# Swapping the halves of q and k for the rotation: a shuffle on VectorE in place of two DMAs

## The diff under test

The two DMAs on SyncE go. VectorE permutes the partitions itself, with one `stream_shuffle` for each tile ahead of its `qsin`, into a `qswap` that has one buffer now. The shuffle permutes within each group of 32 partitions, that is within a head, so it can exchange the first and second half: the columns of Wq and Wk are no longer put in pairs on the host, and the tables of cos and sin follow that order. ScalarE's silu waits for the shuffle of the tile two before it where it waited for the DMA. SyncE's queue reaches its loads of expert weights without the waits of the swaps.

```diff
-PAIRED = [i // 2 + (HD // 2) * (i % 2) for i in range(HD)]
+SWAP = [(i + HD // 2) % HD for i in range(HD)]
...
-    ang = np.arange(SEQ, dtype=f)[None, :] * theta[p % HD // 2][:, None]
+    ang = np.arange(SEQ, dtype=f)[None, :] * theta[p % (HD // 2)][:, None]
     put("cos", np.cos(ang))
-    put("sin", np.sin(ang) * np.where(p % 2 == 0, -1, 1)[:, None].astype(f))
+    put("sin", np.sin(ang) * np.where(p % HD < HD // 2, -1, 1)[:, None].astype(f))
...
-        qswap = sb("qswap", [P, 2, SEQ], F32, a)
+        qswap = sb("qswap", [P, SEQ], F32, a)
...
-            def swap(r, u):
-                wait(sp, "qs_ready", r, u + 1)
-                apart(sp)
-                wait(sp, "sin_done", r, u - 1)
-                apart(sp)
-                for a_ in range(2):
-                    sp.dma_start(qswap[a_:P:2, u % 2, :], qs[1 - a_:P:2, u % 2, :]).then_inc(S(f"swap_in{u % 2}"), 16)
...
-                for u in range(2 * NG):
-                    swap(row, u)
                 wait(sp, "raw_max", row, 0)
-                apart(sp)
...
             def silu_qk(r, u):
                 filled(act, r, "qk", u)
-                wait(act, f"swap_in{u % 2}", r, 32 * (u // 2))
+                wait(act, "swap_done", r, u - 1)
                 wait(act, "cos_done", r, u - 1)
...
                 def rotate(u):
-                    wait(dve, f"swap_in{u % 2}", row, 32 * (u // 2 + 1))
+                    wait(dve, "qs_ready", row, u + 1)
+                    apart(dve)
+                    dve.stream_shuffle(qswap[:, :], qs[:, u % 2, :], SWAP).then_inc(S("swap_done"), 1)
+                    wait(dve, "swap_done", row, u + 1)
                     wait(dve, "qk_ready", row, u)
-                    dve.tensor_tensor(qsin[:, :], qswap[:, u % 2, :], T("sin"), ALU.mult).then_inc(S("sin_done"), 1)
+                    dve.tensor_tensor(qsin[:, :], qswap[:, :], T("sin"), ALU.mult).then_inc(S("sin_done"), 1)
...
-    def paired(w):
-        return np.asarray(w).reshape(DM, NH, HD)[:, :, PAIRED].reshape(DM, DM)
-
...
-        x=np.asarray(L0_attn_x).reshape(NTOK, DM), wq=paired(L0_attn_Wq), wk=paired(L0_attn_Wk), wv=L0_attn_Wv, wo=L0_attn_Wo,
+        x=np.asarray(L0_attn_x).reshape(NTOK, DM), wq=L0_attn_Wq, wk=L0_attn_Wk, wv=L0_attn_Wv, wo=L0_attn_Wo,
```

More of the change, by code:

```diff
@@ L324, in build @@
                 chosen_ready=1, ranks_ready=1, rank_read=1, slots_ready=1, rows_sent=1,
-                qs_ready=2 * NG, swap_in0=32 * NG, swap_in1=32 * NG, sin_done=2 * NG, cos_done=2 * NG, qk_ready=2 * NG,
+                qs_ready=2 * NG, swap_done=2 * NG, sin_done=2 * NG, cos_done=2 * NG, qk_ready=2 * NG,
                 v_ready=TPB, sig_ready=NG, kd_ready=TPB - 1, probs_ready=TPB * HQ, qd_ready=TPB - 1,
@@ L495, in _ @@
         def _(sp):
-            credit(sp, [f"x_in{j}" for j in range(TPB)] + ["xT_out", "o_out0", "o_out1", "raw_in", "swap_in0", "swap_in1"])
+            credit(sp, [f"x_in{j}" for j in range(TPB)] + ["xT_out", "o_out0", "o_out1", "raw_in"])
             def load_x(r, j):
@@ L1077, in _ @@
             credit(dve, ["stat_done", "mv_ready", "xs_ready", "xTl_ready", "logits_ready", "max_ready",
-                         "delta_ready", "route", "chosen_ready", "rank_read", "slots_ready",
+                         "delta_ready", "route", "chosen_ready", "rank_read", "slots_ready", "swap_done",
                          "sin_done", "qk_ready", "kd_ready", "probs_ready", "og_ready", "kv_masked",
```

## The computation

```python
def _lrpe_rotate(x):
    b, n, h, d = x.shape
    half = d // 2
    theta = BASE ** (-2.0 * jnp.arange(half, dtype=jnp.float32) / d)
    ang = jnp.arange(n, dtype=jnp.float32)[:, None] * theta[None, :]
    cos = jnp.cos(ang)[None, :, None, :]
    sin = jnp.sin(ang)[None, :, None, :]
    x1, x2 = (x[..., :half], x[..., half:])
    return jnp.concatenate([x1 * cos - x2 * sin, x1 * sin + x2 * cos], axis=-1)
...
q = _lrpe_rotate(jax.nn.silu(q))
k = _lrpe_rotate(jax.nn.silu(k))
o = _lightning_attn(q, k, v, log_lam).reshape(b, n, d)
gate = x @ Wg1 @ Wg2
o = _gated_group_rmsnorm(o, gate, norm_weight)
return o @ Wo
...
x = x + s * g
```

## Baseline

| | us |
|---|---|
| median of three runs | 1381.87 (1381.01 to 1384.85) |
| the profiled execution, its own time | 1381.01 |
| its span in the trace | 1379.3 |
| VectorE busy | 885.5 (64%) |
| TensorE matmuls busy | 1051.4 (76%) |
| GpSimd busy | 716.6 (52%) |
| ScalarE busy | 396.4 (29%) |

### One profiled run, no edit

One profiled execution on the slowest core, in us unless ns is written; L12 is line 12 of the kernel. 1 busy time (PEld: TensorE's weight loads), 2 busy tenths in 40 slices (PEclk: granted clock), 3 DMA queues, 4 the chain that ended last, 5 costly groups with the idle time before them and its releaser, 6 DMA issues.

```text
span 1379.3 us, 28045 instructions
## 1 busy us (share of the span) xinstructions
PE 1051.4 (76%) x7700; PEld 657.2 (48%) x7701; DVE 885.5 (64%) x1808; ACT 396.4 (29%) x826; POOL 716.6 (52%) x706
## 2 busy tenths in 40 slices
PE   1786868768688588686766678867999996876776
PEld 1354454454453445445436455545666664443442
DVE  6775865857757658586596444433455553888898
ACT  2333424324233233342322212111222221322222
POOL 3272552643706517255153399999900003888886
PEclk9897988969879889798887799988999998989999
DMA  7251432413514325143246699999999997889996
GB/s 262 85 210 52 149 131 80 174 73 108 204 51 154 122 80 202 57 144 149 69 134 264 147 237 259 250 206 234 224 229 223 224 230 259 306 299 321 312 325 220
DMA packets 296955, 257.11 MB, mean 186 GB/s; under 512 B 199344, under 2 KB 219568, under 8 KB 296784
## 3 DMA queue, kind: packets, MB, share of 16 engines
q1 hardware_dynamic: 252096, 139.90, 36.4%
q0 software_dynamic: 24080, 78.92, 17.3%
q10 hardware_dynamic: 20736, 37.76, 9.6%
HBM read 101.05 MB, written 100.93 MB: 146 GB/s over the span
## 4 chain that ended last, share of the span: by engine, by line
PE 30%; DVE 30%; issue 14%; SPq 9%; POOL 7%; DMA 6%; ACT 3%; DVEq 1%; POOLq 0%; ACTq 0%
PE bank L470 21%; DVE acc L1549 7%; SPq L604 6%; POOL expert_rows L722 6%; DVE qkT L1226 5%; DVE qsin L1220 4%; DVE probs L1325 3%; PE bank L1764 3%; DMA xTc<-expert_rows 3%; SPq L601 2%; PE bank L1774 2%; DMA x_d<-in_x_dram 1%; PE bank L1747 1%; DMA qswap<-qs 1%; DVE hf L1507 1%
## 5 line engine op out<-in xcount | busy, mean ns | idle before, releaser
L470 PE MATMUL bank<-we,xTc 128*128 (+1 forms) x2112 | 276.1, 282 | 60.4 <-DMA xTc<-expert_rows 36.4
L470 PEld LDWEIGHTS bank<-we,xTc 128*128 128x128 f16 x2112 | 199.5, 100 | 166.8 <-issue 129.8
L811 POOL DMA_INDIRECT stage<-expert_outputs,idx x128 | 137.7, 1076 | 192.2 <-DVE idx L1540 157.4
L713 POOL TENSOR_TENSOR qcos<-qs,tab 128x512 f32<-128x512 f32 x64 | 100.9, 1582 | 241.1 <-ACT qs L881 150.7
L1507 DVE SCALAR_TENSOR_TENSOR hf<-bank,csc,sg 128x128 f32<-128x128 f32 x176 | 61.5, 349 | 226.7 <-ACT sg L1017 226.7
L1017 ACT ACTIVATE sg<-bank,inv_x 128x128 f32<-128x128 f32 x176 | 64.7, 368 | 439.2 <-PE bank L470 439.2
L722 POOL DMA_INDIRECT expert_rows<-x,slots x128 | 124.2, 971 | 67.3 <-issue 39.6
L470 PE MATMUL bank<-we,h 128*128 (+1 forms) x528 | 145.1, 384 | 0.1
L1549 DVE SCALAR_TENSOR_TENSOR acc<-stage,w_all,acc 128x512 f32<-128x512 f32 x128 | 131.3, 1026 | 10.1 <-DVE acc L1549 2.5
L470 PE MATMUL bank<-w_o,oT_d 128*128 128x512 f16 x384 | 93.7, 396 | 47.0 <-DVE prod L1563 28.7
L1764 PE MATMUL bank<-probs,v_sb 128*32 128x128 f32 x1024 | 48.8, 351 | 96.3 <-DVE probs L1325 96.3
(11 more groups left out here) (181 smaller groups left out, 1730.0 us busy)
## 6 DMA issues: line engine op xcount, KB each, us to landing
expert_outputs<-y_sb ACTq DMA_DIRECT2D x144, 256.0 KB, 2.5
qswap<-qs SPq DMA_DIRECT2D x128, 128.0 KB, 2.0
x_t<-in_x_dram SPq DMA_DIRECT2D x32, 256.0 KB, 5.7
row_columns<-xT SPq DMA_DIRECT2D x32, 256.0 KB, 3.6
normed_attention<-oT SPq DMA_DIRECT2D x32, 256.0 KB, 2.0
xTc<-row_columns SPq DMA_DIRECT2D x32, 256.0 KB, 4.9
oT_d<-normed_attention SPq DMA_DIRECT2D x32, 256.0 KB, 5.0
x_d<-in_x_dram SPq DMA_DIRECT2D x32, 256.0 KB, 6.5
```

The lines of the kernel that those rows point to most:

```text
L470: last = eng.matmul(dst, lhsT, rhs, start=(n == 0), stop=(n == len(pairs) - 1))
L713: pool.tensor_tensor(qcos[:, u % 2, :], qs[:, u % 2, :], T("cos"), ALU.mult).then_inc(S("cos_done"), 1)
L811: pool.indirect_dma_start(out=ygat[:, k, n, :], out_offset=None, in_=yg, in_offset=bass.IndirectOffsetOnAxis(ap=idx[:, k, n:n + 1], axis=0 ...
```

## Measured

Change in run time: +1.0%.

The changed kernel takes 1394.2 us (median of nine runs, 1387.66 to 1405.37) where the kernel before takes 1381.01 us in nine runs beside it (1371.99 to 1388.53): slower by a factor of 1.0103, with a 95% interval of 1.0062 to 1.0145. The profiled execution has a span of 1396.0 us, 16.7 us over the span before.

What follows compares the result with a forecast made beforehand. The rotations were taken to lie in the chain that ends last, counting nearly one for one: 0.8 + 0.75 + 0.4 - 0.6 = 1.35 us lost per turn, 11 us over eight turns, so 1392 us, range 1379 to 1411.

Steps and rivals of the forecast that it cites:

- steady tiles: Rotations with GpSimd's qcos beside them: 2.65 us each in place of 2.47, 0.2 more; four such give 0.8 us a turn.
- The sum: Rotations of one turn: 0.8 + 0.75 + 0.4 - 0.6 = 1.35 us lost, 11 us over eight turns.
- Head of the turn: First rotations, where VectorE idles 4.12 us for the swap's DMA: 0.6 us gained a turn, 2 us at best.
- the 240.8: Time in the trace when the head's second qkT would end with the shuffle, in place of 241.44.
- the rival in which the two exclude one another: Rotations: shuffle and GpSimd's multiply can't run together, each rotation pays about 0.75 us, some 30 us in all.
- Tile 2, without a multiply beside it: Third rotation of the turn, with no GpSimd multiply beside it: pays 0.75 us in full.
- The end of the rotations: Last rotation of the turn, behind four steady ones: pays about 0.4 us more.
- The strongest way to the other side: Head gains its full 2 us, shuffle hides wholly behind qcos: 1 us gained per turn, 1374 us.

## Review

### Why the prediction was right in direction and size, and which terms were off

It said that leaving the swap's DMAs for a VectorE shuffle would make the kernel slower, from 1381.87 to 1392 us (1379 to 1411); measured are 1394.2 us, 1.0103 times the kernel before. The direction, the size and the mechanism in the steady tiles held, but several terms were off.

The sum was a loss of 1.35 us a turn, 11 us in all, from the rotations alone, and that its total lies so near the measured 13 us is partly luck. In the traces the rotations cost 2.0 us a turn in place of 1.35, the slots behind them gave back 1.05 us that the sum doesn't have, and together that is 8.3 us in eight turns. Another 5.7 us come from the stretch from the scatter to the next silu, where the sum has nothing, and 3.5 us of the 16.7 us between the two profiles from later stages that the change doesn't touch; their same code spread over 18 us in the six kernels with the bounds checks.

**The main cause.** The swap by DMA was nearly hidden, and the shuffle is a pass on the engine that ends the rotation chain. From the first silu of a turn to its scatter the kernel before takes 30.17 us. With the DMAs kept and an unused shuffle of each tile added, it takes 31.97 us; with the DMAs taken away too, which is the change, 31.12 us; with neither, 29.31 us (means of seven turns). So eight shuffles cost 1.80 us a turn with the DMAs there and 1.81 without, the DMAs had cost 0.86 us either way, and the change loses 0.94 us a turn. The first turn, whose head gains nothing (17.75 us for 17.73), loses 1.8 us, and the eight make 8.3 us. That part of the loss is shown; the cause of the rest is open.

**Head of the turn: 0.6 us gained, "2 us at best".** The gain was 0.57 us. The reason given was right in kind: VectorE's multiplies and GpSimd's qcos take turns, so work that starts earlier only meets the multiplies earlier. In one turn qsin starts 1.93 us earlier behind qcos; the four multiplies of tiles 0 and 1 then take 4.52 us where they took 3.71 (qsin and qkT of tile 0 1.10 and 1.46 us in place of 0.69 each), and the second shuffle takes 0.72. But the sum isn't one that can be followed: two shuffles, four passes of 0.69 us and three multiplies of 1.25 us make about 8 us one after the other, and the 240.8 that it came to stands for 6.1 us from the start of qcos. It rests on overlaps that it doesn't name, so its agreement (6.17 us in that turn) is partly luck. Without any swap the gain would have been 0.87 us, so 2 us were never to be had.

**Steady tiles: 2.65 us each in place of 2.47.** Measured 2.68. The shuffle (0.73 us, as in tile 2, where no qcos runs) and the qcos beside it (1.27 us) lengthen neither one the other, so the rival in which the two exclude one another, some 30 us, is out. A tile is 0.21 us until qcos starts, 1.27 us of qcos, 0.55 us of qsin behind it and 0.69 us of qkT, nearly the terms of the prediction; the next tile starts 0.07 us ahead of the recorded end. A second shuffle of each tile on top cost just 0.08 us in such a tile. The Trainium skill, in "SBUF — State Buffer", section "Who interferes with whom", says that a VectorE instruction with at most one SBUF input, outside the two-port modes, doesn't contend with GpSimd, while one with two SBUF inputs contends with a GpSimd instruction that reads SBUF. This case's traces agree: shuffles of 0.73 us beside qcos of 1.28 us, and qsin of 1.27 us where it overlaps qcos against 0.69 us where it doesn't.

**Tile 2, without a multiply beside it: 0.75 us more.** Measured 0.58 (2.11 us for 1.53 before, the start of one tile to that of the next). The shuffle and the step to qsin took 0.77 us; 0.18 us came back, as the next shuffle starts 0.07 us ahead of the recorded end of qkT where the next qsin had started 0.11 us behind it.

**The end of the rotations: 0.4 us, mis-sized.** The prediction counted four steady tiles and then one. There are three (3 to 5). In tile 6 GpSimd had gone on to decay_q, whose multiply stretched qkT to 1.64 us: the tile took 3.64 us, 1.17 more than before. Tile 7 took 0.16 us more. So tiles 2 to 7 grew by 2.57 us where 1.95 were expected. The other side of it was missed too: in one turn decay_q, three multiplies of 5.06 us together, runs to 260.55 us before, 1.2 us into VectorE's four small sums of the counts, and after to 263.99, where the sums start at 264.46.

```profile
255.49 5.06 POOL L690 TENSOR_TENSOR qd<-qkT,tab 128x512 f32<-128x512 f32 x3
...
259.36 1.86 DVE L1271 TENSOR_TENSOR count<-count,ranks 128x16 f32<-128x16 f32 x4
```

After:

```profile
264.46 0.81 DVE L1263 TENSOR_TENSOR count<-count,ranks 128x16 f32<-128x16 f32 x4
```

They take 0.81 us in place of 1.86, and the stretch from the last qkT to the scatter became 1.05 us shorter (3.39 for 4.44 us).

**What the sum left out.** The stretch from the scatter to the next silu grew by 0.9 us a turn (60.0 to 60.9), 5.7 us in all, and the prediction had nothing there. It isn't TensorE's busy time: that rose from 41.42 to 43.91 us in one pair of turns, but only because 2.5 us of a projection of v now lie behind the scatter, and with the DMAs kept and a shuffle added it was 44.6 us where the stretch took the old 60.05 us. Nor is it the mean clock, 0.80 in both. The granted clock stands at one of its two levels (1.2 and 2.4 GHz), and in the turns looked at some groups on the chain ran slow after that had run fast before. One pair of turns shows it: the products of keys and values (eight matmuls) right after the score wait, before:

```profile
470.25 1.93 PE L1764 MATMUL bank<-probs,v_sb 128*32 128x128 f32 x32 [7.60 <-DVE probs L1325]
472.11 1.11 PE L1747 MATMUL bank<-tab_all,rms_wide 128*128 128x128 f32 x4
473.02 1.10 PE L1774 MATMUL bank<-v_sb,kd 128*128 128x128 f32 x8
```

and after:

```profile
478.20 1.94 PE L1756 MATMUL bank<-probs,v_sb 128*32 128x128 f32 x32 [8.02 <-DVE probs L1317]
480.06 1.12 PE L1739 MATMUL bank<-tab_all,rms_wide 128*128 128x128 f32 x4
480.97 1.92 PE L1766 MATMUL bank<-v_sb,kd 128*128 128x128 f32 x8
```

TensorE comes out of a wait of 8 us in both; before, the last group ran fast (1.10 us), after, it ran slow (1.92 us), and these 0.8 us lie ahead of the next state. Whether the change is to be blamed for that stays open. With the DMAs and an extra shuffle the stretch took 60.05 us, with two shuffles 59.8 us, without a swap 59.4 us. With a projection put into TensorE's longer pause ahead of the scores the clock of the rotations rose from 0.95 to 1.00, yet the stretch took 60.4 us, between 59.24 and 61.15 from turn to turn. So neither the shuffle nor the missing DMAs lengthen the stretch by themselves; that it hangs on where the slow matmuls fall is argued from these rows and not shown.

**Early loads.** The expert weights and x are now loaded some 21 us earlier in a turn (1.0 us ahead of its first silu, 19.7 us behind it before). It doesn't cause the loss: with these loads held back until the last shuffle no stretch became shorter.

**The strongest way to the other side** was a head that gains 2 us and a shuffle that hides wholly behind qcos. The head gained 0.57 us. The shuffle did run beside qcos in the steady tiles, but each still grew by 0.21 us, as qsin, which had run ahead of qcos, now waits for it; tile 2 grew by 0.58 and tile 6 by 1.17 us.

### What to carry to other kernels

A DMA that landed ahead of its use cost nothing here (tiles 2 to 7 took 14.59 us with the swap's DMAs and 14.59 with no swap at all), so look for the few that are really waited for before work is moved onto the engine that ends the chain. And where VectorE and GpSimd both multiply out of SBUF, lay the passes out one after the other with their turns: the shuffle, a pass with one input, fitted beside GpSimd's multiply and stretched neither, and moving any of them moves who meets whom, also two operations later. With differences of 1%, compare stretches of a loop's turn in the traces: here the later stages, with the same code, spread over 18 us from profile to profile, more than the effect.

### What the runs showed of the hardware

A stream_shuffle of 128x512 fp32 takes 0.73 us, barely more than a multiply of that size (0.69 us), plus a load of its mask of about 0.01 us. The Trainium skill, in "VectorE: DVE Perf Modes", section "The perf-mode tier table (the rule you actually need)", lists it at the 1x rate, with about 2400 ns for 2048 elements; a quarter of that, an estimate from that page, is 0.6 us, and the trace has 0.73.

A second shuffle cost 0.08 us in a steady tile for 0.73 us of work. Not expected was that bounds checks on numbers that TensorE loads in the expert stage cost some 16 us beside the 610 us behind stage A (9 to 27 us over six profiles).
